# Causal mask of the odd heads by ScalarE, residual sum on GpSimd, biases last, and a new order of steps in a fused audio-tower layer

### What does this kernel compute?

```python
def _L0_tok_ref(x, w_emb, b_emb, w1, b1, w2, b2, gamma, beta):
    xt = jnp.transpose(x, (0, 2, 1))
    emb = jnp.einsum('bnl,dl->bnd', xt, w_emb) + b_emb
    h = jax.nn.relu(jnp.einsum('bnd,hd->bnh', emb, w1) + b1)
    gates = jax.nn.softmax(jnp.einsum('bnh,dh->bnd', h, w2) + b2, axis=-1)
    y = emb + emb * gates
    mu = jnp.mean(y, axis=-1, keepdims=True)
    var = jnp.var(y, axis=-1, keepdims=True)
    return (y - mu) * jax.lax.rsqrt(var + EPS) * gamma + beta

# attention, on the layer norm of h
c_kv = x @ W_dkv.T
q_lat = jnp.einsum('bqhd,hdl->bhql', q, k_eff)
attn = jnp.einsum('bhql,bkl->bhqk', q_lat, c_kv) / sqrt(hs)
attn = jnp.where(causal[None, None], attn, -jnp.inf)
attn = jax.nn.softmax(attn, axis=-1)
y_lat = jnp.einsum('bhqk,bkl->bhql', attn, c_kv)
y = jnp.einsum('bhql,hld->bqhd', y_lat, v_eff).reshape(B, T, C)

h = _L0_tok_ref(x, ...)
h = h + attention(_layernorm(h))
h = h + quantised_ffn(_layernorm(h))
```

### What does the change do?

Five things change together.

- For the eight odd heads of batches 2 to 12, ScalarE copies the mask (`diagonal`, now with a third block of zeros) into the head's PSUM bank. The two score matmuls then add to what is there, and the mask matmul is left out. Even heads, and all heads of the other batches, keep it.
- The sum of attention output and residual moves from VectorE to GpSimd.
- The bias matmuls of the embedding and of the gate logits come last into their banks, not first.
- A small Relu runs on ScalarE ahead of everything else.
- The lists of steps of all engines are in a new order, six batches deep where they were five; in the fill the merged weights are made earlier, and hidden pair 1 before pair 0.

```diff
+LAID = range(2, BATCHES - 3)
-STAGES = 5
+STAGES = 6
-        diagonal = sb("diagonal", [TT, 2, TT], BF16)
+        diagonal = sb("diagonal", [TT, 3, TT], BF16)
+        def mask_laid(b, h):
+            return h % 2 == 1 and b.n in LAID
+        def masks_laid(b, h):
+            return (b.n - LAID[0]) * HEADS // 2 + h // 2 + 1
...
# GpSimd (the same function is removed from VectorE)
+            def residual(b):
+                for t in range(TILES):
+                    wait(pool, s_attn[t], b.n + 1)
+                rows = h2[:, 2 * b.n:2 * b.n + TILES, :]
+                pool.tensor_tensor(rows, y_attn[:, :, :], rows, ALU.add).then_inc(s_h2, 1)
...
# ScalarE
+            act.wait_ge(s_pad, 1)
+            act.activation(gate_sum[:, 0:1], bias_ones[0:TT, 0:1], ACT.Relu).then_inc(s_table, 1)
...
+            def mask(b, h):
+                if mask_laid(b, h):
+                    act.wait_ge(s_exp, b.n * HEADS + h - 1)
+                    act.activation(ps_t[0:TT, h % 2, 0:3 * TT], diagonal[:, :, :].rearrange("p a n -> p (a n)"),
+                                   ACT.Copy).then_inc(s_mask, 1)
...
+            def step(p0, p1, p2, p3, p4, p5):
+                exponentials(p4, 6, 2)
+                mask(p4, 9)
+                norm_t(p2)
+                gate(p1)
+                exponentials(p4, 8, 2)
+                mask(p4, 11)
+                first_part(p2, 0)
+                exponentials(p4, 10, 2)
+                mask(p4, 13)
+                second_part(p2, 0)
+                latent(p2)
+                exponentials(p4, 12, 2)
+                mask(p4, 15)
+                attended(p4, 0)
+                first_part(p2, 1)
+                exponentials(p4, 14, 2)
+                mask(p3, 1)
                 second_part(p2, 1)
+                exponentials(p3, 0, 1)
                 hidden(p0, 0)
-                exponentials(p3, 0, 1)
+                exponentials(p3, 1, 1)
+                mask(p3, 3)
+                attended(p4, 1)
+                exponentials(p3, 2, 1)
                 hidden(p0, 1)
...
# VectorE, one step
-                residual(p4)
+                residual_moments(p4)
...
# TensorE
             def bias(to, row):
-                pe.matmul(to.rearrange("p (t n) -> p t n", t=TILES), bias_ones[:, 0:TT],
-                          bias_parts[:, row:row + 1, :].broadcast_to([P, TILES, DIM]),
-                          start=True, stop=False, skip_group_check=True)
+                return pe.matmul(to.rearrange("p (t n) -> p t n", t=TILES), bias_ones[:, 0:TT],
+                                 bias_parts[:, row:row + 1, :].broadcast_to([P, TILES, DIM]),
+                                 start=False, stop=True, skip_group_check=True)
...
                 for h in range(first, first + heads):
                     wait(pe, s_max_rows, 2 * b.n + h // MAX_HEADS + 1)
-                    wait(pe, s_exp, b.n * HEADS + h - 1)
                     q, k = q_stack[b.third][0:rows, h, :], k_stack[b.third][0:rows, h, :]
...
+                    masked_there = mask_laid(b, h)
+                    if masked_there:
+                        pe.wait_ge(s_mask, masks_laid(b, h))
+                    else:
+                        wait(pe, s_exp, b.n * HEADS + h - 1)
+                    pe.matmul(ps_t[0:TT, h % 2, TT:3 * TT], k[:, 0:TT], q[:, 0:SEQ], start=not masked_there,
+                              stop=False, skip_group_check=True)
+                    mm = pe.matmul(ps_t[0:TT, h % 2, 0:TT], k[:, TT:SEQ], q[:, TT:SEQ], start=False,
+                                   stop=masked_there, skip_group_check=True)
+                    if not masked_there:
+                        mm = pe.matmul(ps_t[0:TT, h % 2, 0:SEQ], ident_bf[0:TT, 0:TT], diagonal[:, 0:2, :],
+                                       start=False, stop=True, skip_group_check=True)
+                    mm.then_inc(s_shift_mm, 1)
```

More of the change, by code:

```diff
@@ L383, in drain @@
-            def drain():
+            def step(p0, p1, p2, p3, p4, p5):
+                stacked(p2, 0, 0, s_part1)
+                stacked(p2, 0, 1, s_part2)
+                stacked(p2, 0, 2, s_part3)
+                stacked(p2, 1, 0, s_part1)
+                stacked(p2, 1, 1, s_part2)
+                stacked(p2, 1, 2, s_part3)
+            def drain():
+                stacked(b[13], 0, 0, s_part1)
+                stacked(b[13], 0, 1, s_part2)
+                stacked(b[13], 1, 0, s_part1)
+                stacked(b[13], 0, 2, s_part3)
+                stacked(b[13], 1, 2, s_part3)
+                stacked(b[13], 1, 1, s_part2)
+                stacked(b[14], 0, 0, s_part1)
+                stacked(b[14], 0, 1, s_part2)
+                stacked(b[14], 0, 2, s_part3)
+                stacked(b[14], 1, 0, s_part1)
+                stacked(b[14], 1, 1, s_part2)
+                stacked(b[14], 1, 2, s_part3)
+                stacked(b[15], 1, 0, s_part1)
+                stacked(b[15], 1, 1, s_part2)
+                stacked(b[15], 1, 2, s_part3)
@@ L384, in drain @@
                 stacked(b[15], 0, 0, s_part1)
-                stacked(b[15], 1, 0, s_part1)
                 stacked(b[15], 0, 1, s_part2)
                 stacked(b[15], 0, 2, s_part3)
-                stacked(b[15], 1, 1, s_part2)
-                stacked(b[15], 1, 2, s_part3)
-            schedule(fill, step, range(5, 15), drain)
+            schedule(fill, step, range(6, 15), drain)
         @block.gpsimd
@@ L483, in drain @@
                 inverse_root(b[13], 2)
+                residual(b[14])
                 inverse_root(b[14], 2)
+                residual(b[15])
                 inverse_root(b[15], 2)
-            schedule(fill, step, range(5, 15), drain)
+            schedule(fill, step, range(6, 15), drain)
         @block.scalar
@@ L622, in fill @@
                 latent(b[1])
+                rounded_weights(0)
+                first_part(b[1], 1)
                 second_part(b[1], 0)
-                first_part(b[1], 1)
-                integer_weights(1)
[L626 to L651, removed]
-                attended(b[0], 1)
[L653 to L657, removed]
+                hidden(b[3], 0)
+                second_part(b[1], 1)
+                hidden(b[3], 1)
+                value_rows(b[1])
@@ new lines, in fill @@
+                rounded_weights(1)
+                norm1(b[2])
+                exponentials(b[0], 0, 2)
+                norm_t(b[2])
+                exponentials(b[0], 2, 1)
+                gate(b[3])
+                exponentials(b[0], 3, 1)
+                first_part(b[2], 0)
+                latent(b[2])
+                integer_weights(0)
+                second_part(b[2], 0)
+                exponentials(b[0], 4, 2)
+                first_part(b[2], 1)
+                exponentials(b[0], 6, 2)
@@ L658, in fill @@
+                second_part(b[2], 1)
+                exponentials(b[0], 8, 1)
+                hidden(b[4], 0)
+                exponentials(b[0], 9, 2)
+                hidden(b[4], 1)
+                exponentials(b[0], 11, 4)
+                attended(b[0], 0)
+                exponentials(b[0], 15, 1)
+                integer_weights(1)
+                norm1(b[3])
+                value_rows(b[2])
+                attended(b[0], 1)
+                exponentials(b[1], 0, 2)
                 norm_t(b[3])
-                exponentials(b[1], 8, 2)
+                exponentials(b[1], 2, 4)
@@ new lines, in fill @@
+                attended(b[1], 0)
+                exponentials(b[1], 10, 2)
+                first_part(b[3], 1)
+                exponentials(b[1], 12, 2)
+                second_part(b[3], 1)
+                exponentials(b[1], 14, 2)
+                mask(b[2], 1)
+                exponentials(b[2], 0, 1)
+                hidden(b[5], 0)
+                exponentials(b[2], 1, 2)
+                mask(b[2], 3)
+                attended(b[1], 1)
+                hidden(b[5], 1)
+                exponentials(b[2], 3, 1)
@@ new lines, in fill, with step @@
+                value_rows(b[3])
+                exponentials(b[2], 4, 1)
+                mask(b[2], 5)
+                norm2(b[0])
+                exponentials(b[2], 5, 1)
+                mask(b[2], 7)
+                norm1(b[4])
+            def step(p0, p1, p2, p3, p4, p5):
+                exponentials(p4, 6, 2)
[15 more added lines that the diff above has]
+                mask(p3, 1)
@@ L697, in drain @@
-            def drain():
+                mask(p3, 5)
+                exponentials(p3, 4, 1)
+                norm2(p5)
+                exponentials(p3, 5, 1)
+                mask(p3, 7)
+                norm1(p1)
+            def drain():
+                exponentials(b[11], 6, 2)
+                mask(b[11], 9)
+                exponentials(b[11], 8, 1)
+                norm_t(b[13])
+                exponentials(b[11], 9, 1)
+                mask(b[11], 11)
+                gate(b[14])
+                exponentials(b[11], 10, 1)
+                first_part(b[13], 0)
```

(199 more changed lines are left out.)

582 lines of the change are left out of this document (261 added, 321 removed).

### What did one profiled run look like?

How to read it: one execution, slowest core, us unless ns; L and a number is a source line. 1 busy time by engine, 2 the same in 40 slices (tenths; PEclk the granted TensorE clock), 3 DMA queues, 4 the chain that set the end, 5 groups by cost and what they waited for, 6 DMA issues and landing times. The chain is left out here.

```text
span 515.7 us, 12054 instructions
## 1 busy us (share of the span) xinstructions
PE 466.6 (90%) x3870; PEld 373.9 (73%) x3870; DVE 443.4 (86%) x1800; ACT 326.5 (63%) x661; POOL 94.2 (18%) x147
## 2 busy tenths in 40 slices
PE   6887899999999999999999999999998838884997
PEld 5675678888888888888888888888776624331996
DVE  7297599999999999898999999998998945999675
ACT  0337466675766767576767667676764744985980
POOL 4013032021212122021212122022210016300000
PEclk9999799999999999999999999999998986998899
DMA  8809356281727455371917355372862000000244
GB/s 246 270 2 122 55 69 102 23 120 24 106 47 79 67 59 89 37 111 21 117 32 93 62 64 89 37 115 39 96 98 28 1 1 2 0 1 1 67 134 119
DMA packets 38899, 36.68 MB, mean 71 GB/s; under 512 B 4243, under 2 KB 38326, under 8 KB 38838
## 3 DMA queue, kind: packets, MB, share of 16 engines
q1 hardware_dynamic: 37862, 34.87, 42.3%
q10 hardware_dynamic: 976, 1.05, 0.6%
HBM read 6.65 MB, written 4.10 MB: 21 GB/s over the span
## 5 line engine op out<-in xcount | busy, mean ns | idle before, releaser
L538 ACT ACTIVATE probs<-ps_t 125x375 f32<-125x375 f32 x256 | 118.7, 486 | 90.5 <-PE ps_t L1360 87.5
L947 DVE CUSTOM_DVE_ANT_0 masked<-ps_s,causal 125x250 bf16<-125x250 f32 x256 | 91.3, 413 | 0.0
L433 POOL TENSOR_TENSOR rstd<-var_eps,minus_half 125x2 f32<-125x2 f32 x48 | 33.5, 699 | 257.3 <-DVE var_eps L1001 139.9
L1356 PE MATMUL ps_t<-q_stack,k_stack 112*125 112x250 bf16 x256 | 72.8, 284 | 2.3 <-ACT probs L538 1.8
L1360 PE MATMUL ps_t<-diagonal,ident_bf 125*125 125x250 bf16 x256 | 70.0, 273 | 0.0
L943 DVE CUSTOM_DVE_ANT_0 masked<-ps_s,causal 125x125 bf16<-125x125 f32 x256 | 58.2, 283 | 12.8 <-PE ps_s L1336 12.0
L1278 PE MATMUL bank_a<-w_sb,hid_t 128*125 128x256 f32 x256 | 61.5, 386 | 0.0
L1358 PE MATMUL ps_t<-q_stack,k_stack 112*125 112x125 bf16 x256 | 56.1, 219 | 0.0
L1372 PE MATMUL ps_y<-probs,values 125*32 125x250 f32 (+1 forms) x1024 | 54.6, 330 | 0.0
L1278 PEld LDWEIGHTS bank_a<-w_sb,hid_t 128*125 128x125 f32 x256 | 48.2, 192 | 6.7
L1335 PE MATMUL ps_s<-k_stack,q_stack 96*125 96x125 bf16 x256 | 47.7, 226 | 3.0 <-DMA k_stack<-parts 2.3
(11 more groups left out here) (168 smaller groups left out, 986.9 us busy)
## 6 DMA issues: line engine op xcount, KB each, us to landing
q_stack<-parts SPq DMA_DIRECT2D x96, 128.0 KB, 4.2
k_stack<-parts SPq DMA_DIRECT2D x96, 128.0 KB, 5.1
out<-h SPq DMA_DIRECT2D x16, 224.0 KB
n_rows<-f_w_t SPq DMA_DIRECT2D x2, 1024.0 KB, 9.6
x_sb<-x SPq DMA_DIRECT2D x2, 750.0 KB, 10.1
n_rows<-w_t ACTq DMA_DIRECT2D x1, 512.0 KB, 4.0
w_sb<-w_t SPq DMA_DIRECT2D x1, 512.0 KB
out<-h SPq DMA_DIRECT2D x16, 26.0 KB
```

The lines of the kernel that those rows point to most:

```text
L538: act.activation(probs[g % 2][:, :, j, :], ps_t[0:TT, h % 2, 0:3 * TT], ACT.Exp, scale=HEAD_DIM ** -0.5).then_inc(s_exp, 1)
L947: dve.tensor_tensor_reduce(masked[:, j, TT:], ps_s[0:TT, 1 + j // 2, j % 2 * SEQ:(j % 2 + 1) * SEQ], causal[:, :], 1.0, LOWEST, ALU.add, A ...
L1356: pe.matmul(ps_t[0:TT, h % 2, TT:3 * TT], k[:, 0:TT], q[:, 0:SEQ], start=True, stop=False, skip_group_check=True)
```

### How fast was the old version?

| | |
|---|---|
| median of three runs | 516.91 us |
| profiled execution | 517.65 us |
| its span, mean granted TensorE clock | 515.7 us, 0.967 |
| TensorE matmul busy | 466.6 us (90%) |
| VectorE busy | 443.4 us (86%) |
| ScalarE busy | 326.5 us (63%) |
| GpSimd busy | 94.2 us (18%) |
| mask matmuls (line 1360) | 256, busy 70.0 us, 273 ns each |
| exponentials (line 538) | 256, busy 118.7 us, 486 ns each, 90.5 us idle before them |

### Faster or slower?

The edit saved 2.6% of the run time.

The changed kernel takes 504.12 us (median of four runs, 501.61 to 504.88) against 516.72 us for the kernel before in the same comparison: ratio 0.9744, 95% interval 0.9715 to 0.9773, so 12.6 us less. The forecast was 509.5 us, 7.4 us less.

What follows compares the result with a forecast made beforehand. TensorE was taken to set the pace in the steady steps; 516.9 less 5.8 for the masks and 1.5 for the fill, drain and second part zero, gave 509.6. Predicted: 509.5 us, range 502.5 to 518.5.

Steps and rivals of the forecast that it cites:

- two terms set at nothing: VectorE's relief from the residual sum, given no saving in the total, and the drain, put at zero.
- one set at 1.5 us: The fill: biases last, earlier merged weights and a function table loaded ahead return some 1.5 us, an estimate.
- TensorE sets the pace and stays the limit: Steady steps: TensorE, busy 59.8 and 59.9 of 60 us, paces them and stays the limit after the change.
- the sum's leaving VectorE: Steady steps: VectorE loses 16 sums of 0.684 us, 10.9 us, to GpSimd; no saving entered in the total.
- The masks: Batches with masked heads: 88 mask matmuls fewer on TensorE at 0.11 us, 9.7 us, 60% kept: 5.8 us less.
- The fill: First 60 us, TensorE idle for 13.5: biases last, earlier merged weights and early function table return some 1.5 us.
- Drain and second part at zero: After the steady steps: no time saved in the drain or in the second part.
- The warning of slower: Odd heads: mask waits in ScalarE's order, TensorE stands 1.5 us more per batch than saved, about 524 us; slower 0.20.

### Why was the prediction right in its direction and short in its size?

**The main cause.** The change took 12.6 us off 516.7, where 7.4 had been forecast. The measured 504.1 us is inside the range that was stated, 502.5 to 518.5, but not by way of the sum that was worked out: two terms set at nothing and one set at 1.5 us turned out large, so it was the width of the range that took it in. The largest single part is that VectorE's residual sum no longer stands between the first two groups of score maxima: in the new order with the sum there and the masks on TensorE the kernel took 515.0 us, and with the sum on GpSimd 507.7 us. It is the place that counts, since with the masks by ScalarE the kernel took 509.5 us with VectorE's sum between the maxima, 504.3 us with the same sum at the end of VectorE's step, and 504.1 us with it on GpSimd. Between the maxima it delays the release of the score banks: TensorE's matmuls waited for them in each of seven steps, up to 0.9 us, 4.5 us in 160; with the sum at the step's end, 0.6 us. VectorE's load was the same in either case, 21.9 to 22.0 us a step. That GpSimd takes the sum brings nothing beyond this in the changed kernel, as its sum drew out one of VectorE's copies from 0.68 to 1.79 us in most steps; with the two kept apart the kernel took 500.6 us. The masks by ScalarE give another 3.6 us (507.7 to 504.1), or 5.5 us where the sum still stands between the maxima (515.0 to 509.5), and the new order with the two smaller edits, biases last and an early Relu, gives 1.8 us by itself.

**None of this works in the old order.** With the masks alone in it the kernel took 515.6 us, and with masks and sum moved 515.5 us, though with both TensorE was busy for 3.2 us less in 160 and VectorE for 6.3 us less. TensorE's matmuls waited 3.5 us instead of 0.5 for the stacked keys, and VectorE 9.2 instead of 4.3 us for the scores. That a chain of hand-overs from VectorE's split through ScalarE, GpSimd and a transfer back to TensorE holds that step at 23.2 us fits these waits, but no run shortened it, so it is argued and not shown.

**TensorE sets the pace and stays the limit: half right, and the step that failed.** The prediction took its gain from TensorE's time alone. TensorE was busy for 59.8 of 60 us before, but busy time includes matmuls drawn out behind one another, and VectorE stood at 57.9 of 60 at the same time. Only in one kernel did TensorE have no gap: with the sum on GpSimd and the masks on TensorE it was busy for 160.00 of 160 us at 23.1 us a step. In the changed kernel it waits for VectorE's maxima again, 4.0 us of 160 in its weight loads and 1.1 in its matmuls. The prediction priced the sum's leaving VectorE at nothing; in the new order it was worth 5 to 7 us.

**The masks: right in mechanism, over-sized for the change as it is.** The prediction had 88 matmuls at 0.11 us, 9.7 us, and kept 60% of it, 5.8 us. Measured were 5.5 us in the new order with VectorE's sum between the maxima, which is close to the forecast, 3.6 us with the sum on GpSimd, as in the change, and 1.9 us in the old order. The share kept thus depends on what else holds the step. The copies cost ScalarE 489 ns each, as forecast, and it had the room: 86% busy, and its wait ahead of the exponentials fell from 41.2 to 7.6 us in 150.

**The fill: under-sized.** The prediction gave 1.5 us. The mark of batch 5 came 5.9 us earlier, and 3.7 us of that are there with the new order alone (141.5 against 145.2 us); moving the sum to GpSimd gives 1.9 more, the masks 0.3. These shares are rough, as the first mark of kernels with the same code up to there came at 30.6 in one execution and at 32.6 us in another. The early Relu is a small part: it took the function table's load of 1.28 us from behind the first hidden layer's matmuls to the time when ScalarE had nothing to do, and the first hidden layer came at 14.0 instead of 15.1 us. With the preparation of the feed-forward weights moved back ahead of batches 1 and 2, later marks came 2.5 to 4 us later in the profile, and 2.7 us of it were there before the granted clock fell, to a mean of 0.83 between 50 and 60 us; the timed runs, 505.5 us, can't tell that from 504.1.

**Drain and second part at zero: wrong for the drain.** From the mark of batch 12 to the first GELU the kernel before took 124.1 us, the new order alone 122.5, with the sum on GpSimd 121.2, and with the masks too 120.7; with masks and sum moved in the old order it was 124.2. So about half of the drain's 3.4 us comes with the new order, most of the rest with the sum and a little with the last masks; which entry of the lists does it stays open. The second part, which is the same code before and after, was shorter by 1.2 us between the profiled executions. Between two kernels in the old order it differed as much, 83.1 and 82.0 us, so no effect of the change on it is shown.

**The warning of slower: didn't come.** It expected the mask to wait behind other work of ScalarE and TensorE to stand for it, 1.5 us more in each batch than it saves. In the whole profiled execution of the changed kernel TensorE stood for a mask copy once, for 0.2 us.

### What carries over to other kernels?

When two in-order engines are both over 90% busy, price an operation by what stands behind it in its list: 0.68 us a step between the instructions that release another engine's banks cost 5 us over this kernel, and at the end of the step nothing that could be seen. Count a relief only after asking which wait then ends last; in the old order the time taken off two engines came back as waits. Two savings that relieve the same step don't add: each was worth less with the other in place (3.6 and 5.4 us) than alone (5.5 and 7.3 us). Before moving work from VectorE to GpSimd, look at which of VectorE's copies starts at the same moment.

### What did the runs show of the hardware?

GpSimd's sum of two 125x512 f32 operands and VectorE's bf16 copy of 16x1750 hardly run side by side: begun 0.02 us behind the sum the copy took 1.79 instead of 0.68 us, and begun 0.02 us behind the copy the sum took 1.67 instead of 1.27 us. That took back most of what VectorE had been spared (busy 440.1 us after, 443.4 before, with 10.9 us of sums gone), and moving one entry of VectorE's list behind the copy, so that the two no longer met, took the kernel from 504.1 to 500.6 us. The granted clock fell in the fill, to a mean of 0.66 over 50 to 60 us in the kernel before, right behind a stretch in which TensorE was busy for 7.6 of 10 us; in the changed kernel, busy for 8.4 us of the same stretch, it stayed at 1.00. A mask copy of 125x375 from bf16 into a PSUM bank by ScalarE took 489 ns, as long as the exponential of the same bank (484 ns).
